# ScalarE issues image loads, the next image's head moves into the diagonal layer, and unread products stand in the waits between layers

## The diff under test

ScalarE issues the loads that fall in the square layers (units 0 to 4 of the next image). Units 5 and 6 are loaded twice: into free slots during layer 2, for their statistics alone, and once more within layer 0 of their own image. Unit 14 goes to slot 18, so the stages become slots 16, 17, 15, 6, 7 in the order of TURN_STAGE. The columns that the edge products read are copied by VectorE early in the diagonal layer, and the copy (edge_kept) releases the loads in place of edge_conv; the edge products move from after half 7 to after half 21. The raw mean, the variance and the logits stand behind halves 29, 30 and 31 in TensorE's order. In each seam TensorE gets 4 unread products of 128 x 288 ahead of the group mean and 8 behind it. Behind the first four come the same two group-mean products; the wait for the last eviction is now after them. The flat products of the diagonal layer stand before its first half.

```diff
-RAW_SLOTS = (20, 21, 22, 23, 24, *range(6, UNITS), 19)
-FIRST_SLOTS = (5, 4, 3, *(16, 17, 18) * 4)
+RAW_SLOTS = (20, 21, 22, 23, 24, *range(6, UNITS - 1), 18, 19)
+FIRST_SLOTS = (5, 4, 3, *(16, 17, 15) * 4)
...
-STAGE_SLOTS = (16, 17, 18)
+STAGE_SLOTS = (16, 17, 15, 6, 7)
 STAGES = len(STAGE_SLOTS)
-EARLY = (0, 1, 2, 3, 4)
+TURN_STAGE = (0, 1, 0, 2, 1, 0, 2, 1, 0, 2, 1, 0, 3, 4, 1, 2)
+LATE = (5, 6)
+PEEKED = (5, 6)
+PEEK_SLOTS = (20, 21)
+PEEK_AT = ((2, 0), (2, 2))
+EARLY = (4, 2, 3, 0, 1)
 EARLY_AT = (1, 3, 5, 7, 9)
-ARRIVAL = (15, 14, 13, 12, 11, 10, 9, 8, 7, 6, 5)
+ARRIVAL = (15, 14, 13, 12, 11, 10, 9, 8, 7)
+MEAN_AFTER, VARIANCE_AFTER, LOGITS_AFTER, FLAT_AFTER = 29, 30, 31, 31
...
-EDGE_AFTER = 7
+EDGE_AFTER = 21
+EDGE_TAPS = 6
...
+IDLE_BEFORE, IDLE_BEHIND = 4, 8
...
+        edge_taps = stats
...
         def padded_level(img, layer, units):
-            return img * UNITS + (UNITS if layer == 0 and units > len(EARLY) else units)
+            if layer > 0:
+                return img * UNITS + units
+            return img * UNITS + (len(EARLY) if units <= len(EARLY) else UNITS - 1 if units == LATE[1] else UNITS)
...
         @block.sync
...
+            for u in (*EARLY, *LATE):
+                sp.dma_start(slot_run(native(0, u)), dram_unit(x, 0, u)).then_inc(raw_in[u], DMA)
...
+            sp.wait_ge(padded[0], UNITS - 2)
...
         @block.gpsimd
...
+            for u in ARRIVAL:
+                pool.dma_start(slot_run(native(0, u)), dram_unit(x, 0, u)).then_inc(raw_in[u], DMA)
             for u in (*EARLY, *ARRIVAL):
-                pool.dma_start(slot_run(native(0, u)), dram_unit(x, 0, u)).then_inc(raw_in[u], DMA)
-            for u in EARLY:
                 reflect_raw(0, u)
             for u in range(RING):
                 next_rows(0, 0, u)
-            for u in ARRIVAL:
+            for u in LATE:
...
+                        if layer == 0 and u in (1, 2):
+                            with pool.If(img > 0):
+                                reflect_raw(img, LATE[u - 1])
...
-                        if layer == 2 and u in EARLY_AT:
-                            with pool.If(img < N_IMG - 1):
-                                load_after(img, EARLY[EARLY_AT.index(u)], 1, HALVES - 1)
...
+                level = pool.to_reg(evict_level(img, LAST - 1, HALVES - 1))
+                pool.wait_ge(filled, 1)
+                pool.wait_ge(evicted, level)
                 for n, u in enumerate([UNITS - 1, 0, 1, *range(UNITS - 2, 1, -1)]):
                     level_unit(img, n, u)
-                    if n == 2:
+                    if n in (2, 3):
                         with pool.If(img < N_IMG - 1):
-                            load_after(img, ARRIVAL[0], LAST - 1, HALVES - 1)
+                            load_after(img, ARRIVAL[n - 2], LAST - 1, HALVES - 1)
                 with pool.If(img < N_IMG - 1):
                     level = pool.to_reg(img + 1)
                     pool.wait_ge(filled, 1)
-                    pool.wait_ge(edge_conv, level)
-                    for i, u in enumerate(ARRIVAL[1:]):
+                    pool.wait_ge(edge_kept, level)
+                    for i, u in enumerate(ARRIVAL[2:]):
                         load_after(img, u, LAST, 2 * ORDER.index(native(0, u) - 1) + 1)
-                        if i >= 2:
-                            reflect_raw(img + 1, ARRIVAL[i - 2])
-                    for u in range(RING):
-                        first_rows(img + 1, u)
+                        if i >= 1:
+                            reflect_raw(img + 1, ARRIVAL[i - 1])
+                    first_rows(img + 1, 0)
+                    first_rows(img + 1, 1)
+                    first_rows(img + 1, 2)
                     for u in ARRIVAL[-3:]:
...
         @block.scalar
...
+            def load_next(img, u):
+
+                following = nc.s_assert_within(img + 1, 1, N_IMG - 1, skip_runtime_bounds_check_because="only images before the last come here")
+                act.dma_start(slot_run(native(0, u)), dram_unit(x, following, u)).then_inc(raw_in[u], DMA)
+
+            def peek_next(img, j):
+
+                following = nc.s_assert_within(img + 1, 1, N_IMG - 1, skip_runtime_bounds_check_because="only images before the last come here")
+                level = act.to_reg(conv_level(img, 0, HALVES - 1))
+                act.wait_ge(filled, 1)
+                act.wait_ge(conv_done, level)
+                act.dma_start(slot_run(PEEK_SLOTS[j]), dram_unit(x, following, PEEKED[j])).then_inc(peeked[j], DMA)
+
+            def load_over_peek(img, u, j):
+
+                level = act.to_reg(raw_stats_level(img + 1, 2 * j + 1))
+                act.wait_ge(filled, 1)
+                act.wait_ge(raw_stats_done, level)
+                load_next(img, u)
...
+            def load_late(img, u):
+
+                b = STAGE_SLOTS.index(native(0, u))
+                level = act.to_reg(img * (out_uses(b) * DMA))
+                act.wait_ge(filled, 1)
+                act.wait_ge(x_out[b], level)
+                act.dma_start(slot_run(native(0, u)), dram_unit(x, img, u)).then_inc(raw_in[u], DMA)
...
+                        if layer == 0 and n in (0, 3):
+                            with act.If(img > 0):
+                                load_late(img, LATE[n // 3])
+                        if (layer, n / 2) in PEEK_AT:
+                            with act.If(img < N_IMG - 1):
+                                peek_next(img, PEEK_AT.index((layer, n // 2)))
+                        if layer == 2 and n / 2 in EARLY_AT:
+                            early = EARLY[EARLY_AT.index(n // 2)]
+                            with act.If(img < N_IMG - 1):
+                                if native(0, early) in PEEK_SLOTS:
+                                    load_over_peek(img, early, PEEK_SLOTS.index(native(0, early)))
+                                else:
+                                    load_after(img, early, 1, HALVES - 1)
...
+                        b = TURN_STAGE[turn]
+                        uses = TURN_STAGE[:turn].count(b)
+                        if uses > 0:
+                            level = act.to_reg(img * (out_uses(b) * DMA) + uses * DMA)
+                            act.wait_ge(filled, 1)
+                            act.wait_ge(x_out[b], level)
+                        else:
+                            with act.If(img > 0):
+                                level = act.to_reg(img * (out_uses(b) * DMA))
+                                act.wait_ge(filled, 1)
+                                act.wait_ge(x_out[b], level)
+                    if n == 2 * TURN_STAGE.index(2):
+                        level = act.to_reg(img + 1)
                         act.wait_ge(filled, 1)
-                        act.wait_ge(x_out[turn % STAGES], level)
-                    elif n % 2 == 0:
-                        with act.If(img > 0):
-                            level = act.to_reg(img * (out_uses(turn % STAGES) * DMA))
-                            act.wait_ge(filled, 1)
-                            act.wait_ge(x_out[turn % STAGES], level)
+                        act.wait_ge(edge_kept, level)
...
         @block.vector
...
+            def peek_statistics(img, j):
+
+                level = dve.to_reg(img * DMA + DMA)
+                dve.wait_ge(filled, 1)
+                dve.wait_ge(peeked[j], level)
+                raw_statistics(PEEKED[j], PEEK_SLOTS[j])
...
+                    if (layer, (n - 6) / 2) in PEEK_AT:
+                        with dve.If(img < N_IMG - 1):
+                            peek_statistics(img, PEEK_AT.index((layer, (n - 6) // 2)))
...
+                level = dve.to_reg(img * UNITS + UNITS)
+                dve.wait_ge(filled, 1)
+                dve.wait_ge(padded[LAST], level)
+                nc.vector.tensor_copy(edge_taps[:, :, :, :], image[:, 0:UNITS, :, 0:EDGE_TAPS]).then_inc(edge_kept, 1)
...
         @block.tensor
...
-                                        image[SIDE * from_h:SIDE * from_h + SIDE, from_u:from_u + n, from_k, at:at + 1].rearrange("p u c -> p (u c)"),
+                                        edge_taps[SIDE * from_h:SIDE * from_h + SIDE, from_u:from_u + n, from_k, at:at + 1].rearrange("p u c -> p (u c)"),
...
-                pe.wait_ge(padded[LAST], img * UNITS + UNITS)
+                pe.wait_ge(edge_kept, img + 1)
...
+            def keep_busy(out, n):
+
+                for _ in range(n):
+                    nc.tensor.matmul(out, ones[:, :], expert_w[:, 0, :], start=True, stop=True, skip_group_check=True)
+
             def moments(img, layer):
 
+                pe.wait_ge(evicted, evict_level(img, layer - 1, HALVES - 3))
+                keep_busy(psum[:, 1, 0, 0:EXPERT_COLS], IDLE_BEFORE)
                 pe.wait_ge(early_done, square_layers(img, layer - 1))
                 nc.tensor.matmul(moments_ps, group_avg[:, WHOLE, :], early_agg[:, :], start=True, stop=False, skip_group_check=True)
```

(79 more changed lines are left out.)

## The computation

```python
def _gn(v, G=8, eps=1e-5):   # mean and variance over 2 channels x H x W
    ...
pooled = x.mean(axis=(2, 3))                                  # layer 0: weights mixed from three experts
routing = softmax(pooled @ fc_w.T + fc_b, axis=1)
kernels = einsum('bn,noihw->boihw', routing, w_experts)
x = x + conv3x3(pad_reflect(_gn(x)), kernels) + bias          # layer 0
x = x + circular_conv3x3(_gn(x), w1)                          # layer 1
x = x + circular_conv3x3(_gn(x), w2)                          # layer 2
x = x + conv(_gn(x), filter_w[..., :, None] * eye(5), padding=2)   # layer 3: a diagonal 5 x 5 kernel
```

## Where the time went without the edit

| | before |
|---|---|
| time, median of 3 runs | 3170.92 us (3166.57 to 3175.30) |
| the profiled execution's own time, and its span | 3179.69 us, 3177.6 us |
| TensorE products (PE), busy | 2803.5 us, 88% |
| VectorE, ScalarE, GpSimd busy | 47%, 37%, 22% |
| granted TensorE clock, mean | 0.96 |
| moved by DMA | 687.17 MB, mean 216 GB/s |
| a unit's load, a unit's store: median from issue to landing | 12.5 us, 12.2 us |
| PE idle before diagonal products (L896) | 109.2 us |
| PE waiting for the raw mean's input (L984), 8 times | 83.0 us, longest (ahead of image 0) 66.1 us |

### Profiler output for the unedited kernel

One profiled execution on the slowest core, in us unless ns is written; L12 is line 12 of the kernel. 1 busy time (PEld: TensorE's weight loads), 2 busy tenths in 40 slices (PEclk: granted clock), 3 DMA queues, 4 the chain that ended last, 5 costly groups with the idle time before them and its releaser, 6 DMA issues.

```text
span 3177.6 us, 121345 instructions
## 1 busy us (share of the span) xinstructions
PE 2803.5 (88%) x51470; PEld 1260.5 (40%) x51470; DVE 1487.9 (47%) x2696; ACT 1161.1 (37%) x1147; POOL 684.2 (22%) x2122
## 2 busy tenths in 40 slices
PE   0999979999799996999879998799987999889998
PEld 0254423355235442354324543234432345323443
DVE  5544445544445444554345544454544545345441
ACT  0433333433334233343333333333343333433334
POOL 2222212212122121221212222222121221222211
PEclk9999999999999998999999999999999999999998
DMA  7766498774977658777597785976768667787645
GB/s 269 211 185 185 159 353 209 196 195 161 334 194 205 191 178 329 191 203 206 191 312 187 183 224 207 297 188 178 221 249 265 184 182 200 289 244 187 168 125 214
DMA packets 115288, 687.17 MB, mean 216 GB/s; under 512 B 30976, under 2 KB 31616, under 8 KB 34048
## 3 DMA queue, kind: packets, MB, share of 16 engines
q0 software_dynamic: 56320, 339.54, 35.9%
q1 hardware_dynamic: 58368, 339.40, 35.0%
HBM read 136.95 MB, written 134.49 MB: 85 GB/s over the span
## 4 chain that ended last, share of the span: by engine, by line
PE 79%; DMA 11%; DVE 3%; issue 3%; ACT 2%; POOL 1%; SPq 1%; DVEq 0%; another core or an unknown queue 0%; POOLq 0%; ACTq 0%
PE psum L867 69%; PE psum L896 9%; DMA image<-x 6%; DMA out<-image 4%; DMA image<-image 1%; ACT image L543 1%; DVE stats L652 1%; ACT image L519 1%; PE psum L913 0%; POOL root L372 0%; SPq L278 0%; DVE raw_stats L622 0%; PE psum L979 0%; DVE agg L710 0%; DVE square_w L746 0%
## 5 line engine op out<-in xcount | busy, mean ns | idle before, releaser
L867 PE MATMUL psum<-image,square_w 64*32 64x512 f32 x40960 | 2262.7, 599 | 52.2 <-DVE square_w L746 43.0
L867 PEld LDWEIGHTS psum<-image,square_w 64*32 64x32 f32 x40960 | 1034.0, 107 | 1242.8 <-issue 1172.0
L527 ACT ACTIVATE image<-psum,square_offset 128x1024 f32<-128x1024 f32 x720 | 803.1, 1115 | 1459.6 <-PE psum L867 1290.1
L639 DVE BATCH_NORM_STATS2 stats<-image 128x6 f32<-128x512 f32 x720 | 499.5, 694 | 1035.6 <-ACT image L527 1029.4
L896 PE MATMUL psum<-image,diagonal_w 64*32 64x512 f32 x8192 | 489.7, 615 | 109.2 <-ACT image L543 78.9
L411 POOL DMA_DIRECT2D image<-image x360 | 177.7, 494 | 1524.4 <-PE psum L867 860.3
L640 DVE BATCH_NORM_STATS2 stats<-image 128x6 f32<-128x512 f32 x720 | 487.1, 677 | 0.0
L622 DVE BATCH_NORM_STATS2 raw_stats<-image 128x6 f32<-128x512 f32 x512 | 315.4, 680 | 326.6 <-DMA image<-x 313.3
L543 ACT ACTIVATE image<-psum,offset 128x1024 f32<-128x1024 f32 x232 | 250.7, 1112 | 369.0 <-PE psum L896 178.7
L896 PEld LDWEIGHTS psum<-image,diagonal_w 64*32 64x32 f32 x8192 | 171.4, 109 | 400.0 <-issue 220.3
L413 POOL DMA_DIRECT2D image<-image x360 | 176.4, 490 | 20.4 <-issue 18.2
(11 more groups left out here) (88 smaller groups left out, 582.2 us busy)
## 6 DMA issues: line engine op xcount, KB each, us to landing
image<-image SPq DMA_DIRECT2D x752, 259.0 KB, 5.2
image<-image POOLq DMA_DIRECT2D x744, 259.0 KB, 5.2
image<-x POOLq DMA_DIRECT2D x128, 1036.0 KB, 12.5
out<-image SPq DMA_DIRECT2D x128, 1024.0 KB, 12.2
image<-image SPq DMA_DIRECT2D x16, 194.2 KB, 5.5
image<-image POOLq DMA_DIRECT2D x16, 194.2 KB, 4.2
image<-image POOLq DMA_DIRECT2D x32, 64.8 KB, 4.5
image<-image SPq DMA_DIRECT2D x16, 64.8 KB, 6.0
```

The lines of the kernel that those rows point to most:

```text
L527: nc.scalar.activation(image[:, u, 2 * m:2 * m + 2, at:at + W], psum[:, n % 4, :, :], ACT.Identity, bias=square_offset[:, :], scale=1.0).t ...
L639: nc.vector.bn_stats(stats[:, u, 2 * m, :], image[:, u, 2 * m, at:at + W])
L867: last = nc.tensor.matmul(psum[Q * cg:Q * cg + Q, n % 4, h, :], *p[t], start=(t == 0), stop=(t == taps(layer) - 1), tile_position=(SIDE * ...
```

## On the chip

The kernel now needs 0.83% more time.

The changed kernel takes 3204.18 us (median of 4 runs, 3195.43 to 3207.61), the kernel before 3170.73 us in the same comparison: ratio 1.0083, 95% interval 1.0064 to 1.0102. It is slower by 33 us between the two medians (the recorded ratio alone would be 26 us), where 126 us faster was forecast. The profiled execution is the quickest of the four, 3195.43 us with a span of 3193.3 us, and that of the kernel before was 9 us above its median, so the traces show only 16 us of the 33.

What follows compares the result with a forecast made beforehand. TensorE was taken to set the time, busy 88% of the span. Gains of 27 and 8 us at seams and 105 us between images, less 14 us in layer 0, made 126 us: 3045 us, range 2985 to 3120 us.

Steps and rivals of the forecast that it cites:

- layer 0's price: Layer 0: units 5 and 6, loaded within it, give back 2 us an image, 14 us in all.
- way to slower: Late loads stop layer 0 14 us an image, unread products overrun; about 3235 us; chance of slower by over 0.3%: 0.07.
- The change of image and the diagonal layer give 15 us for each of seven images: Between images: fewer loads, earlier starts, mean and variance within the diagonal layer; 15 us less per change, 105 us.
- the sum: Whole kernel: 27 + 8 + 105 - 14 = 126 us less, so 3045 us.
- A seam, the wait between two layers, gains 1.7 us: Ahead of layers 1 and 2: held clock gains 1.7 us, 27 us over 16 seams; diagonal layer's seams 8 us.
- The second half: Seams: unread products run at half clock and overrun 5 us at 24 seams.

## Afterwards

### Why the prediction was wrong

**The main cause is the loading of units 5 and 6 within layer 0.** With these two loads an image left out, and nothing else, the changed kernel took 3136.4 us in place of 3204.2, 68 us less, and 1.03% less than the kernel before. The forecast had the transfers nearly right where they leave and wrong where they arrive: it put layer 0's price at 2 us an image without a row for it, and in its way to slower the late units themselves came too late. What stopped was unit 3, which reads neither of them. In every one of the seven images TensorE stood 3.8 to 10.4 us (7.6 in the mean) ahead of unit 3, because the last shifted copy that feeds it took 11.5 to 17.3 us from issue to landing, 13.68 us in image 3. In the first 25 us of that image's layer 0 SyncE's copies of 259 KB had a median of 11.5 us with the two loads of 1036 KB beside them, and 6.4 us without. The layer grew by 2.3 us more than the stop against the kernel with the unread products alone; the clock has a part in that, as it was 0.50 over the first 2.9 us behind the stop of image 3. The DMA engines were 0.97 to 1.02 busy from the start of layer 0 until TensorE went on. The loads came beside the last two stores of the diagonal layer, which SyncE issued 2.7 us before layer 0 began and at its start; those stores alone are not the cause, as without the loads the longest stop was 1.0 us. Nor is it that copies had to wait for the late units: in image 3 those for unit 3 were issued by 1263.25 us, before the first late unit landed at 1268.03.

ScalarE issues those loads from a queue of its own, and that did not keep them apart from the copies. The Trainium skill, DMA: Bandwidth & Descriptors, section Issuing engines are not separate DMA queues, says that transfers started by ScalarE, SyncE or GpSimd run on the same 16 engines and interleave; the trace agrees, with copies of SyncE's and of GpSimd's queue both slowed (11.5 against 6.4 us, and 9.6 against 5.7 us).

Point by point:

- *The change of image and the diagonal layer give 15 us for each of seven images.* Right in direction, less in size: 87.5 us became 75.3, 12.2 us, in all 85 of the 105 us, and 13 of these 85 come with the unread products (85.7 us with them alone). TensorE's wait for evictions fell from 78.9 to 33.1 us in all, and 5.5 us remained from the last half to layer 0, where it was 12.0 (the forecast read it off image 2, 14.5 us, the longest of the seven). With units 5 and 6 loaded in the diagonal layer again, three stages for five and the head's products behind the last half, the two stretches went back to 84.3 us. So these three together carry the gain; how it divides among them no run shows.
- *Layer 0 gives back 2 us an image.* This is the step that failed most: 8.0 us measured against the kernel before (86.5 to 94.5), and 9.9 us against the kernel with the unread products alone (84.6). What left the diagonal layer was given back one layer on. With units 5 and 6 loaded in the diagonal layer again the kernel took 3172.9 us: they cost 31 us more than they brought, 7.6 us of it at the start.
- *The start was not in the sum.* It took 21 us more. SyncE's new seven loads stood ahead of the constants that VectorE waits for; its first statistics began at 46.8 us, before at 13.1. With the constants issued first the kernel took 3167.2 us, 37 us less, and layer 0 of image 0 started at 67.9 us, where it was 95.4 in the changed kernel and 74.5 before.
- *Layer 2 was not in the sum either.* It went from 113.0 to 115.4 us in images 0 to 6, though with the unread products alone it is 110.9. With units 5 and 6 loaded in the diagonal layer again, and so their first reads in layer 2 gone, it was 113.1: half of this. What the other half is was not isolated; it is not the late loads, as without them layer 2 stayed at 115.4. That layer holds ScalarE's early loads in each case.
- *A seam, the wait between two layers, gains 1.7 us (35 us in all) by the warm clock less an overrun of 1.2 us.* The mechanism and the total are right, the terms are not. An unread product took 0.50 us (0.48 estimated), the waits ahead of layers 1 and 2 grew by 1.2 us, and alone in the kernel before the products took the time from 3177.0 to 3146.9 us, ratio 0.9911 (0.9895 to 0.9928). But the layers behind those waits shrank by 2.0 us and not by 2.9, so such a seam gained 0.8 us, about 13 us in 16 seams where 27 were forecast. In the two profiled executions, which are 39 us apart, the diagonal layer gained some 10 us net where 8 were forecast, and layer 0 some 13 us where nothing was. Only so does the total come near the forecast's 35 us, by luck; why layer 0 gains was not isolated. The overrun was there to be taken: with five products for eight behind the group mean the changed kernel took 3179.0 us, 25 us less, and the clock held as well.
- *The strongest way to slower* was that late loads land only after 21 us and stop layer 0 for 14 us an image, and that unread products run at half clock and overrun by 5 us. The stop came, 3.8 to 10.4 us long, and the layer grew by 8 to 10 us; but the late loads landed in 11.0 to 17.7 us, and the unit that had to wait was another. The second half did not happen (granted clock 1.00 over the unread products). Its sum does not come out either: 7 x 14 = 98 us of stops and 24 x 5 = 120 us of overruns, less half of the 105 us, give about 3336 us, not 3235.

The account then is: unread products -30 us; all the rest +57 us by the medians, 55 us between the spans of the two profiled executions. By the stretches that is +22 at the start, +70 in layer 0, +32 in layer 2, -73 in the diagonal layer and the change of image, +5 in the last diagonal layer, +3 in the waits ahead of the layers and -3.5 behind the last product. The last diagonal layer, which has no loads, is 63.3 us in the changed kernel and 58.7 with the products alone; TensorE idles 2.9 us in it between the edge products, with no releaser in the trace. That was not followed up.

With the three costs mended together (constants first, five products, units 5 and 6 not late) the kernel took 3141.5 us, ratio 0.9886 (0.9869 to 0.9903) to before. Alone the edits took off 37, 25 and 31 us, together 63 us and not 93. Counting for the constants only their 27.5 us at the start, and 7.6 us of those once, the sum is 76 us, so 13 us are missing; why stays open. The time is 5 us below that of the unread products alone in the kernel before (3146.9 us, intervals overlapping), so no run shows that the rest of the change gains anything.

### What to carry to other kernels

Moving transfers out of a stretch that is full of them gains only if the stretch that takes them has room: ask of the new place not when the moved data is needed, but which other transfers are in flight there and how much slack they have, here a copy whose slot comes free ten microseconds before its unit is due. When loads are added to a queue, look at what stood first in it: four constants behind seven large loads put the first product of layer 0 off by 27.5 us. Filling a known wait of TensorE with unread products was worth its clock here, 30 us of 3177, and their number is to be set by the wait they fill.

### What the runs showed of the hardware

- Four unread 128 x 288 float32 products ahead of the mean and five behind it, half a microsecond each, kept the granted clock at 1.00 across a seam of 5.8 to 6.0 us. In the kernel before it was 0.50 behind the same seam, in whose last 3 us TensorE had worked 0.38 us. Five behind the mean held it as eight did, and took 2.53 us against 3.99 us.
- The clock falls also in the middle of a layer. TensorE's stop of 7.5 us ahead of unit 3 brought it down, and the next products ran at 0.50; the windows of the changed kernel:

```profile
1264.00:1269.60 5.60, 5.60 (x112) 1.92 (x96) 3.03 (x6) 2.23 (x2) 0.62 (x3) 1.00 0.98 213
1269.60:1277.10 7.50, 0.11 (x8) 0.00 (x0) 1.48 (x3) 1.12 (x1) 1.97 (x6) 0.74 1.01 216
1277.10:1280.00 2.90, 2.83 (x32) 1.02 (x40) 0.00 (x0) 0.00 (x0) 0.11 (x1) 0.50 0.90 231
```

- In the first two of these windows the DMA engines are busy 0.98 and 1.01 and move only 213 and 216 GB/s, where at 1.02 in the diagonal layer of the kernel before they moved 427 GB/s. The same busy share went with half the bytes.
